# Attention and mixture-of-experts block: the causal mask of the maximum pass moves from TensorE to VectorE

## The chip, the cores and the metric

The kernel runs on one core of a Trainium2 chip. The time is device microseconds (us) for one execution of the whole program on that core. TensorE is called PE below (PEld is its weight load), VectorE DVE, ScalarE ACT, GpSimd POOL; SP is the engine that issues most of the transfers.

## The reference

A transformer block over x of 8 batches, 512 tokens and 128 channels: layer norm, attention with 16 heads of 8 channels, output projection, layer norm and residual; then layer norm, a router that picks 2 of 16 experts, experts of hidden size 64 and a shared expert, layer norm and residual. All arrays are float32. What the change touches is the softmax of the attention:

```python
scores = jnp.einsum('bqhd,bkhd->bhqk', q, k) * attn_scale[0]
mask = _chunk_mask(T, CHUNK)
scores = jnp.where(mask[None, None], -jnp.inf, scores)
attn = jax.nn.softmax(scores, axis=-1)
out = jnp.einsum('bhqk,bkhd->bqhd', attn, v).reshape(B, T, C)
```

In tiles of 128 queries by 128 keys the mask allows every key tile to the right of the diagonal, forbids every one to the left, and on the diagonal tile allows a part, in chunks of 64. So a query tile `t` needs the 512 - 128t keys from its own tile to the end.

## The kernel before

The program first runs the attention of all batches, then the experts of all batches. The 16 heads of a batch are worked in four groups `g` of four heads, so the attention has 32 groups. One group has two passes over its scores.

The **maximum pass** computes scores with queries on the partitions and takes each row's maximum over the keys. It is cut into the six units of `MAX_UNITS`: query tile 0 by two heads, twice; tile 1 by two heads, twice; tiles 2 and 3 with all four heads. `scores(b, g, u)` on PE puts a unit into `ps_a[u % 2]` (two buffers of two banks) by a matmul for each bank and then adds the mask of the diagonal tile by a second matmul for each bank: the identity (`ident_bf`) times `mask_bf`, both bfloat16, accumulated over the first 128 columns of every head. `maxima(b, g, u)` on DVE takes the negated maximum of the unit's heads with one `tensor_reduce` into `negmax`, and counts up `maxes_done`. PE waits on `maxes_done` of the unit two before, since that frees the buffer.

When the six maxima of a group are there, `split_shift` on POOL splits them into a high and a low part, `shift_rows` on PE transposes these and `place_shift` on ACT writes them as eight further rows of the query operand `qd`. The key operand `km` has the constant 1 in these rows (`shape_constants`, copied in by `clear_operand`), so that the second pass gets scores minus maximum out of the same matmul.

The **second pass** (`scores_T` on PE, 11 units of `EXP_UNITS` through the two banks of `ps_b`) computes the transposed scores, ACT takes their exponential (L747), POOL zeroes the forbidden parts, and `values` on PE multiplies by the values.

All engines run orders written out by hand. `iteration` on PE interleaves, for group `g`, the second pass of that group, `values` of the group before, and, by `units_ahead`, the units 3, 4, 5 of the next group and 0, 1, 2 of the one after it. Between these stand the steps of the batch before (transposes, output projection) and of the batch after (projections). `iteration` on DVE goes through the same six units `m` and has the batch's other vector work behind them: `norm_stats` (L891, L895), `normalise` (L901), `split_lo` (L914), `split_qk_lo` (L921), `normalise_o` (L941, L943) and `add_bo` (L949). Of these, `norm_stats(1, ...)` and `normalise(1, ...)` of the attention output have `inverse_deviation(1, ...)` on POOL (L1248, L1251) between them, which in POOL's order stands behind `split_shift` of the next group.

Of the kernel before, what the change touches and what calls it, by code (L numbers as in the profile page):

```python
# [33 lines left out]
BF16 = mybir.dt.bfloat16  # L34
# [4 lines left out]
P = 128  # L39
# [82 lines left out]
def shape_constants():  # L122

    c = np.zeros((P, NCONST), np.float32)
    c[:, IDENT:IDENT + P] = np.eye(P)
    q, k = np.arange(P)[:, None], np.arange(P)[None, :]
    allowed = (k // CHUNK > q // CHUNK) | ((k // CHUNK == q // CHUNK) & (k <= q))
    c[:, MASK:MASK + P] = np.where(allowed, 0.0, MASKED)
    for p in range(NP - 1):
        for col in range(P):  # L130
            for half in range(2):
                c[half * E + 2 * p + col // INTER, SEL + p * P + col] = 1.0
    c[:, TRI:TRI + EG * EG] = (np.arange(EG)[None, :] < np.arange(EG)[:, None]).astype(np.float32).reshape(1, -1)
    c[:, REV:REV + E] = E - np.arange(E)
    for j in range(HG):
        c[ROWS + j, ONES + j] = c[ROWS + HG + j, ONES + j] = 1.0
    return c


def block_kernel(nc, x, w_attn, cols, w13, w2, b13, gate_w, rows, be2, const, out):  # L140
    ctx = ExitStack()
    with ctx:
        def sb(name, shape, dt=F32):
            return ctx.enter_context(nc.sbuf_tensor(name, shape, dt))
# [7 lines left out]
        ident_bf = sb("ident_bf", [P, P], BF16)  # L152
        mask_bf = sb("mask_bf", [P, P], BF16)
# [30 lines left out]
        negmax = sb("negmax", [P, 2, NT, HG])  # L184
# [81 lines left out]
        xf_in = [sem("xf_in0"), sem("xf_in1")]  # L266
        wait_carrier = [sem("wait_carrier_dve"), sem("wait_carrier_pool")]
# [118 lines left out]
        def _(pe):  # L386
# [34 lines left out]
            def scores(b, g, u):  # L421
# [14 lines left out]
                for bank, js in zip(banks, heads_of):  # L436
                    nc.tensor.matmul(bank[:, :, 0:width], qd[0:ROWS, g, P * t:P * t + P],  # L437
                                     km[0:ROWS, g, js[0]:js[-1] + 1, P * t:T], start=True, stop=False)
                for bank, js in zip(banks, heads_of):
                    last = nc.tensor.matmul(bank[:, :, 0:P], ident_bf[:, :],  # L440
                                            mask_bf[:, :].unsqueeze(1).broadcast_to([P, len(js), P]),
                                            start=False, stop=True)
# [142 lines left out]
            pe.wait_ge(small_hi, 3)  # L585
# [123 lines left out]
        def _(act):  # L709
# [101 lines left out]
            nc.scalar.activation(ident_bf[:, :], cst[:, IDENT:IDENT + P], ACT.Identity).then_inc(small_hi, 1)  # L811
            nc.scalar.activation(mask_bf[:, :], cst[:, MASK:MASK + P], ACT.Identity).then_inc(small_hi, 1)
            nc.scalar.activation(col[:, 5:6], col[:, 0:1], ACT.Identity, scale=col[:, 4:5]).then_inc(small_hi, 1)
            split_hi(use_number(None, "xT"), xnT_hi[:, :], 0.0, xT_hi)
            act.wait_ge(small_hi, 3)
# [71 lines left out]
        def _(dve):  # L887
# [37 lines left out]
            def maxima(b, g, u):  # L925
                t, heads = MAX_UNITS[u]
                n = b * G + g
                if u == 0 and not (isinstance(n, int) and n < 2):
                    dve.wait_ge(shift_split, n - 1)
                dve.wait_ge(scores_ready, n * NU + (u + 1))  # L930
                width = T - P * t
                pitch = 512 if width > 256 else width
                src = ps_a[u % 2][:, 0:len(heads) * pitch].rearrange("p (h k) -> p h k", k=pitch)[:, :, 0:width]
                nc.vector.tensor_reduce(negmax[:, g % 2, t, heads[0]:heads[0] + len(heads)], src, AX.X, ALU.max,  # L934
                                        negate=True).then_inc(maxes_done, 1)
# [198 lines left out]
            nc.vector.memset(halfneg[:, :], -0.5).then_inc(half_set, 1)  # L1134
            dve.wait_ge(x_first, 16)
# [102 lines left out]
        def _(pool):  # L1238
# [43 lines left out]
            def split_shift(b, g):  # L1282
# [6 lines left out]
                src = negmax[:, g % 2, :, :]  # L1289
# [143 lines left out]
```

## Time and profile before

| | us |
|---|---|
| median of 3 runs | 656.36 |
| lowest, highest | 651.88, 657.89 |
| profiled execution, its own time | 655.15 |
| span of its instructions | 653.3 |
| PE busy | 596.8 |
| DVE busy | 474.3 |
| ACT busy | 361.6 |
| POOL busy | 305.6 |

The span is what the trace covers, from the first to the last instruction; the profiled execution's own time is 1.85 us longer. Matmuls overlap each other in the records, so that a PE shown busy can still have free time; the chain of waits shows it better. `place_shift` (L735) runs once for each group, and its starts are used below to cut the attention into windows of one group each: in the batch shown they are at 285.27, 297.63, 311.00, 322.86 and 334.56 us. The first two of the 32 such starts are at 37.92 and 47.14 us, the last at 419.77 us.

### The profile page before, as it was taken

The page shows a single profiled execution, that of the slowest core. Times are in us where ns is not written, and L with a number is a line of the kernel's source. Part 1 is how long each engine was busy: PE and PEld are TensorE (multiplying, and loading weights), DVE is VectorE, ACT ScalarE, POOL GpSimd, SP SyncE. Part 2 cuts the span into 40 slices and gives each one's busy share as a digit, 9 for nine tenths or more (in the row PEclk, how much of TensorE's full clock was granted, in tenths as well). Part 3 has the DMA queues.
Part 4 walks back from the last instruction along what each step waited for, and adds up shares of the span by engine and source line. Part 5 has one row for each costly group of instructions (what it writes and reads, how often), then busy time and mean ns, then how long its engine had stood idle before and what let it go on. Part 6 is the DMA issues. An engine that isn't in the chain of part 4 may idle for free.

```text
span 653.3 us, 12439 instructions
## 1 busy us (share of the span) xinstructions
PE 596.8 (91%) x3688; PEld 389.6 (60%) x3688; DVE 474.3 (73%) x949; ACT 361.6 (55%) x641; POOL 305.6 (47%) x449
## 2 busy tenths in 40 slices
PE   2589999999999999999999999878998879999993
PEld 2355556556556656656656656445876557787772
DVE  3685666886876867877876778894687986767764
ACT  2056666666556656666666666544456345555451
POOL 5713534534633632642642543442474435656553
PEclk9678999999989989999999999969999999999997
DMA  8320210220220210221221223000102011011001
GB/s 270 86 42 15 51 34 16 53 64 15 51 63 5 57 34 32 50 43 36 48 44 36 48 44 102 2 29 4 34 1 81 0 49 49 2 48 48 16 0 33
DMA packets 20717, 28.35 MB, mean 43 GB/s; under 512 B 4272, under 2 KB 9040, under 8 KB 20560
## 3 DMA queue, kind: packets, MB, share of 16 engines
q1 hardware_dynamic: 20688, 28.00, 17.6%
q8 instruction: 14, 0.23, 0.1%
q14 instruction: 15, 0.12, 0.1%
HBM read 9.11 MB, written 6.29 MB: 24 GB/s over the span
## 4 chain that ended last, share of the span: by engine, by line
PE 69%; DVE 13%; POOL 5%; issue 5%; ACT 4%; DMA 1%; SPq 1%; POOLq 0%; ACTq 0%; DVEq 0%
PE ps_b L470 13%; PE ps_o L486 12%; PE ps_a L437 10%; PE ps_a L440 4%; PE ps_a L397 4%; DVE negmax L934 4%; PE ps_a L399 4%; PE ps_a L398 4%; PE ps_m L496 2%; POOL km L1371 2%; DVE after L901 2%; PE ps_o L397 2%; PE ps_o L398 2%; PE ps_o L399 2%; POOL rstd L1251 2%
## 5 line engine op out<-in xcount | busy, mean ns | idle before, releaser
L747 ACT ACTIVATE pt<-ps_b 128x512 f32<-128x512 f32 (+1 forms) x352 | 191.5, 558 | 129.7 <-PE ps_b L470 125.7
L934 DVE TENSOR_REDUCE negmax<-ps_a 128x2 f32<-128x1024 f32 (+2 forms) x192 | 196.9, 1040 | 49.1 <-PE ps_a L440 47.1
L470 PE MATMUL ps_b<-qd,km 104*128 104x256 f32 (+3 forms) x512 | 169.5, 391 | 5.4 <-ACT pt L747 4.3
L1371 POOL TENSOR_TENSOR km<-pt,km 128x512 fp32r<-128x512 f32 x72 | 92.9, 1291 | 91.8 <-ACT km L838 90.8
L470 PEld LDWEIGHTS ps_b<-qd,km 104*128 104x128 f32 x512 | 86.2, 197 | 75.8 <-ACT pt L747 36.9
L437 PE MATMUL ps_a<-km,qd 96*128 96x512 f32 (+1 forms) x352 | 116.2, 405 | 10.6 <-DMA km<-qk_split 7.4
L1274 POOL TENSOR_SCALAR_AFFINE_SELECT pt<-pt 64x512 f32<-64x512 f32 x128 | 88.4, 690 | 76.5 <-ACT pt L747 56.7
L486 PE MATMUL ps_o<-pt,vaug 128*32 128x512 f32 (+3 forms) x1024 | 100.9, 470 | 0.9 <-POOL pt L1279 0.9
L831 ACT ACTIVATE pt<-ps_a,b13c 128x512 f32<-128x512 f32 x72 | 49.4, 688 | 63.1 <-PE ps_a L399 62.2
L1168 DVE SCALAR_TENSOR_TENSOR pt<-ps_a,b13c,pt 128x512 f32<-128x512 f32 x64 | 47.8, 747 | 35.8 <-PE ps_b L615 31.1
L437 PEld LDWEIGHTS ps_a<-km,qd 96*128 96x128 f32 x352 | 64.1, 201 | 15.8 <-issue 7.5
L440 PE MATMUL ps_a<-mask_bf,ident_bf 128*128 128x128 bf16 (+2 forms) x352 | 64.1, 258 | 0.0
L397 PE MATMUL ps_a<-xfT_hi,w_hi 128*128 128x512 f32 x144 | 59.8, 415 | 4.2 <-DVE pt L1171 4.2
L1290 POOL TENSOR_SCALAR shift<-negmax 128x16 fp32r<-128x16 f32 x32 | 7.1, 223 | 117.1 <-DVE negmax L934 117.1
L399 PE MATMUL ps_a<-xfT_hi,w_lo 128*128 128x512 f32 x144 | 57.4, 398 | 0.0
L398 PE MATMUL ps_a<-xfT_lo,w_hi 128*128 128x512 f32 x144 | 57.3, 398 | 0.0
L838 ACT ACTIVATE km<-pt 128x512 fp32r<-128x512 f32 x72 | 44.9, 623 | 17.8 <-DVE pt L1171 17.1
L440 PEld LDWEIGHTS ps_a<-mask_bf,ident_bf 128*128 128x128 bf16 x352 | 22.4, 102 | 47.5 <-issue 47.5
L1171 DVE TENSOR_TENSOR pt<-ps_b,pt 128x512 f32<-128x512 f32 x64 | 44.3, 692 | 2.2
L486 PEld LDWEIGHTS ps_o<-pt,vaug 128*32 128x32 f32 x1024 | 21.0, 110 | 30.0 <-issue 24.3
L1279 POOL MEMSET pt<- 64x512 f32 x64 | 33.2, 518 | 9.9 <-POOL pt L1274 9.9
L397 PE MATMUL ps_o<-km,w_hi 128*128 128x512 f32 x72 | 30.0, 417 | 7.5 <-POOL km L1371 7.5
(151 smaller groups left out, 863.4 us busy)
## 6 DMA issues: line engine op xcount, KB each, us to landing
qd<-qk_split SPq DMA_DIRECT2D x32, 128.0 KB
km<-qk_split SPq DMA_DIRECT2D x128, 32.0 KB
qd<-qk_split SPq DMA_DIRECT2D x32, 64.0 KB
km<-qk_split SPq DMA_DIRECT2D x128, 16.0 KB
xfT_kept<-xfs_hi SPq DMA_DIRECT2D x8, 256.0 KB, 2.1
xfT_kept<-xfs_lo SPq DMA_DIRECT2D x8, 256.0 KB, 2.2
xfT_hi<-xfT_kept SPq DMA_DIRECT2D x8, 256.0 KB, 3.1
xfT_lo<-xfT_kept SPq DMA_DIRECT2D x8, 256.0 KB, 3.3
```

Source lines behind the costliest of these rows:

```text
L397: nc.tensor.matmul(dst, lhs_hi, rhs_hi, start=start, stop=False)
L398: nc.tensor.matmul(dst, lhs_hi, rhs_lo, start=False, stop=False)
L399: return nc.tensor.matmul(dst, lhs_lo, rhs_hi, start=False, stop=stop)
L437: nc.tensor.matmul(bank[:, :, 0:width], qd[0:ROWS, g, P * t:P * t + P], km[0:ROWS, g, js[0]:js[-1] + 1, P * t:T], start=True, stop=False)
L440: last = nc.tensor.matmul(bank[:, :, 0:P], ident_bf[:, :], mask_bf[:, :].unsqueeze(1).broadcast_to([P, len(js), P]), start=False, stop=True)
L470: last = nc.tensor.matmul(bank[:, i * width:i * width + width], km[0:ROWS_SHIFTED, g, j, P * k:P * k + P], qd[0:ROWS_SHIFTED, g, 0:width], ...
L486: last = nc.tensor.matmul(ps_o[32 * j:32 * j + VW, 0:width], vaug[:, k, HG * g + j, :], pt[:, k, j, T - width:T], start=k == NT - 1, stop= ...
L747: nc.scalar.activation(pt[:, k, heads[0]:heads[0] + len(heads), T - width:T], src, ACT.Exp).then_inc(exps_done, 1)
L831: nc.scalar.activation(silu[p % 3], ps_h1[par], ACT.Silu, bias=b13c[:, 0, p:p + 1]).then_inc(silu_done, 1)
L934: nc.vector.tensor_reduce(negmax[:, g % 2, t, heads[0]:heads[0] + len(heads)], src, AX.X, ALU.max, negate=True).then_inc(maxes_done, 1)
L1274: nc.gpsimd.affine_select(out=v, in_=v, compare_op=ALU.is_ge, fill=0.0, base=0, pattern=[[0, 2], [0, HG], [1, CHUNK]], channel_multiplier= ...
L1371: nc.gpsimd.tensor_tensor(h_lo[p % 3], hbuf[p % 3], h_hi[p % 3].bitcast(F32), ALU.subtract).then_inc(h_split, 1)
```

## The change

The two mask matmuls of a unit (one where all four heads share a bank) are gone, and with them `ident_bf` and `mask_bf`. A row `mask_row` of 512 columns in bfloat16 takes their place: the mask in its first 128 columns, zeros behind. On DVE the one `tensor_reduce` of a unit becomes one `tensor_tensor_reduce` for each head: it adds the first columns of `mask_row` to the head's scores, writes the sum back over them in `ps_a`, and leaves the maximum in `rowmax`. The maximum is no longer negated, so the constant in `km` becomes -1. DVE also counts up a semaphore once in a unit ahead of the first of these, to carry a wait.

```diff
-        c[ROWS + j, ONES + j] = c[ROWS + HG + j, ONES + j] = 1.0
+        c[ROWS + j, ONES + j] = c[ROWS + HG + j, ONES + j] = -1.0
...
-        ident_bf = sb("ident_bf", [P, P], BF16)
-        mask_bf = sb("mask_bf", [P, P], BF16)
+        mask_row = sb("mask_row", [P, T], BF16)
...
                 for bank, js in zip(banks, heads_of):
-                    nc.tensor.matmul(bank[:, :, 0:width], qd[0:ROWS, g, P * t:P * t + P],
-                                     km[0:ROWS, g, js[0]:js[-1] + 1, P * t:T], start=True, stop=False)
-                for bank, js in zip(banks, heads_of):
-                    last = nc.tensor.matmul(bank[:, :, 0:P], ident_bf[:, :],
-                                            mask_bf[:, :].unsqueeze(1).broadcast_to([P, len(js), P]),
-                                            start=False, stop=True)
+                    last = nc.tensor.matmul(bank[:, :, 0:width], qd[0:ROWS, g, P * t:P * t + P],
+                                            km[0:ROWS, g, js[0]:js[-1] + 1, P * t:T], start=True, stop=True)
                 last.then_inc(scores_ready, 1)
...
                 dve.wait_ge(scores_ready, n * NU + (u + 1))
+                dve.sem_inc(wait_carrier[0], 1)
                 width = T - P * t
                 pitch = 512 if width > 256 else width
-                src = ps_a[u % 2][:, 0:len(heads) * pitch].rearrange("p (h k) -> p h k", k=pitch)[:, :, 0:width]
-                nc.vector.tensor_reduce(negmax[:, g % 2, t, heads[0]:heads[0] + len(heads)], src, AX.X, ALU.max,
-                                        negate=True).then_inc(maxes_done, 1)
+                for i, j in enumerate(heads):
+                    row_scores = ps_a[u % 2][:, i * pitch:i * pitch + width]
+                    last = nc.vector.tensor_tensor_reduce(
+                        row_scores, row_scores, mask_row[:, 0:width], 1.0, MASKED, ALU.add, ALU.max,
+                        accum_out=rowmax[:, g % 2, t, j:j + 1])
+                last.then_inc(maxes_done, 1)
...
-                src = negmax[:, g % 2, :, :]
+                src = rowmax[:, g % 2, :, :]
```

On DVE, at the unit of query tile 2 that belongs to group 2 of a batch (behind `add_bo`, ahead of the statistics of the attention output), stood:

```order
L949 TENSOR_TENSOR after<-ps_m,row 128x512 [waits misc_ready]
L930 REGISTER_ALU
L934 TENSOR_REDUCE negmax<-ps_a 128x4 [waits scores_ready]
L891 BN_STATS bst<-after 128x6 [waits misc_evacuated]
L891 BN_STATS bst<-after 128x6 x3
```

and now stands:

```order
L949 TENSOR_TENSOR after<-ps_m,row 128x512 [waits misc_ready]
L926 REGISTER_ALU
L932 ISA ps_a,rowmax<-ps_a,mask_row 128x256 [waits scores_ready]
L932 ISA rowmax 128x1
L932 ISA ps_a,rowmax<-ps_a,mask_row 128x256
L932 ISA rowmax 128x1
L932 ISA ps_a,rowmax<-ps_a,mask_row 128x256
L932 ISA rowmax 128x1
L932 ISA ps_a,rowmax<-ps_a,mask_row 128x256
L932 ISA rowmax 128x1
L887 BN_STATS bst<-after 128x6 [waits misc_evacuated]
L887 BN_STATS bst<-after 128x6 x3
```

Each `tensor_tensor_reduce` is two instructions, one over the head's columns and one that writes the 128x1 maximum; nothing else on DVE changes its place. On PE, at the last two units of a group with the projection between them, stood:

```order
L437 MATMUL ps_a<-km,qd 128x512
L437 MATMUL ps_a<-km,qd 128x512
L440 MATMUL ps_a<-mask_bf,ident_bf 128x2x128 x2
L397 MATMUL ps_m<-xnT_hi,wa_hi 128x512 [waits misc_evacuated]
L398 MATMUL ps_m<-xnT_lo,wa_hi 128x512
L399 MATMUL ps_m<-xnT_hi,wa_lo 128x512
```

and now stands:

```order
L437 MATMUL ps_a<-km,qd 128x512
L437 MATMUL ps_a<-km,qd 128x512
L397 MATMUL ps_m<-xnT_hi,wa_hi 128x512 [waits misc_evacuated]
L398 MATMUL ps_m<-xnT_lo,wa_hi 128x512
L399 MATMUL ps_m<-xnT_hi,wa_lo 128x512
```

The mask matmuls drop out and what followed them moves up; a group loses 11 of them.

## Rows read from the trace of the kernel before

**Rows 1.** The page: tenths in 40 slices, the granted clock, and the chain by line.

```profile
PE   2589999999999999999999999878998879999993
...
PEclk9678999999989989999999999969999999999997
...
PE 69%; DVE 13%; POOL 5%; issue 5%; ACT 4%; DMA 1%; SPq 1%; POOLq 0%; ACTq 0%; DVEq 0%
PE ps_b L470 13%; PE ps_o L486 12%; PE ps_a L437 10%; PE ps_a L440 4%; PE ps_a L397 4%; DVE negmax L934 4%; PE ps_a L399 4%; PE ps_a L398 4%; PE ps_m L496 2%; POOL km L1371 2%; DVE after L901 2%; PE ps_o L397 2%; PE ps_o L398 2%; PE ps_o L399 2%; POOL rstd L1251 2%
```

**Rows 2.** Who waited for whom, whole span: us in total, times, longest.

```profile
DVE negmax L934 <- PE ps_a L440: 47.1, 69, 3.3
...
PEld ps_a L437 <- DVE negmax L934: 5.8, 12, 0.9
...
PE ps_a L437 <- DVE negmax L934: 3.0, 8, 0.7
```

**Rows 3.** Busy time in the four windows of one batch.

```profile
285.27:297.63 12.36, 11.90 (x91) 7.08 (x89) 9.16 (x20) 7.98 (x15) 4.94 (x12) 1.00 0.28 74
297.63:311.00 13.37, 13.35 (x98) 8.38 (x98) 9.30 (x17) 8.29 (x15) 4.43 (x9) 1.00 0.00 0
311.00:322.86 11.86, 11.86 (x93) 7.24 (x91) 9.03 (x21) 7.57 (x14) 6.34 (x12) 1.00 0.30 58
322.86:334.56 11.70, 11.45 (x88) 6.80 (x88) 10.74 (x23) 7.60 (x14) 7.09 (x12) 1.00 0.24 42
sum 49.29, PE 48.55 PEld 29.51 DVE 38.23 ACT 31.44 POOL 22.79; mean PE 12.14 PEld 7.38 DVE 9.56 ACT 7.86 POOL 5.70
```

**Rows 4.** The chain of waits from 311 to 326 us: start, us, what.

```profile
311.89 0.13 PE ps_a L440 x2
...
316.92 0.25 PE ps_a L440 x2
317.19 1.22 DVE negmax L934
...
319.72 0.59 DVE negmax L934
...
321.67 1.03 POOL rstd L1251
...
324.54 1.13 DVE negmax L934
...
325.72 0.45 PE ps_a L437
```

**Rows 5.** Timeline of DVE in the same batch: start, us, merged instructions, idle time before.

```profile
318.33 0.86 DVE L891 BATCH_NORM_STATS2 bst<-after 128x6 f32<-128x128 f32 x4
319.34 0.38 DVE L895 BATCH_NORM_AGGREGATE mv<-bst 128x2 f32<-128x6 f32 x4
...
332.51 2.36 DVE L934 TENSOR_REDUCE negmax<-ps_a 128x2 f32<-128x1024 f32 x2
```

**Rows 6.** Groups of DVE instructions by shape, whole span: busy, mean ns | idle.

```profile
L934 DVE TENSOR_REDUCE negmax<-ps_a 128x2 f32<-128x1024 f32 x64 | 76.6, 1219 | 16.8 <-PE ps_a L440 16.6
...
L934 DVE TENSOR_REDUCE negmax<-ps_a 128x2 f32<-128x768 f32 x64 | 60.1, 951 | 9.1 <-PE ps_a L440 7.8 <-issue 0.9
...
L1171 DVE TENSOR_TENSOR pt<-ps_b,pt 128x512 f32<-128x512 f32 x64 | 44.3, 692 | 2.2
...
L895 DVE BATCH_NORM_AGGREGATE mv<-bst 128x2 f32<-128x6 f32 x128 | 12.2, 157 | 4.7 <-DVE bst L891 1.2
...
L943 DVE TENSOR_TENSOR after<-ps_m,rsum 128x128 f32<-128x128 f32 x32 | 9.3, 292 | 1.1
...
L891 DVE BATCH_NORM_STATS2 bst<-after 128x6 f32<-128x128 f32 x32 | 6.9, 278 | 0.0
```

**Rows 7.** Timeline of DVE in the prologue, the nine units ahead of the first group.

```profile
26.43 3.52 DVE L934 TENSOR_REDUCE negmax<-ps_a 128x2 f32<-128x1024 f32 x3 [3.30 <-PE ps_a L440]
...
34.50 3.52 DVE L934 TENSOR_REDUCE negmax<-ps_a 128x2 f32<-128x1024 f32 x3 [0.96 <-PE ps_a L440]
```

More of the change, by code:

```diff
@@ L183, in block_kernel @@
         vraw = sb("vraw", [P, NT, C])
-        negmax = sb("negmax", [P, 2, NT, HG])
+        rowmax = sb("rowmax", [P, 2, NT, HG])
         shift = sb("shift", [P, NT, 2 * HG])
@@ L266, in block_kernel @@
         xf_in = [sem("xf_in0"), sem("xf_in1")]
+        mask_cleared, masked_written = sem("mask_cleared"), sem("masked_written")
         wait_carrier = [sem("wait_carrier_dve"), sem("wait_carrier_pool")]
@@ L584, in _ @@
             project_tokens(use_number(None, "v"), 2, xnT_hi, xnT_lo)
-            pe.wait_ge(small_hi, 3)
+            pe.wait_ge(small_hi, 2)
             pe.wait_ge(misc_evacuated, len(STAGE))
@@ L810, in _ @@
             act.wait_ge(const_in, 80)
-            nc.scalar.activation(ident_bf[:, :], cst[:, IDENT:IDENT + P], ACT.Identity).then_inc(small_hi, 1)
-            nc.scalar.activation(mask_bf[:, :], cst[:, MASK:MASK + P], ACT.Identity).then_inc(small_hi, 1)
+            act.wait_ge(mask_cleared, 1)
+            nc.scalar.activation(mask_row[:, 0:P], cst[:, MASK:MASK + P], ACT.Identity).then_inc(small_hi, 1)
             nc.scalar.activation(col[:, 5:6], col[:, 0:1], ACT.Identity, scale=col[:, 4:5]).then_inc(small_hi, 1)
             split_hi(use_number(None, "xT"), xnT_hi[:, :], 0.0, xT_hi)
-            act.wait_ge(small_hi, 3)
+            act.wait_ge(small_hi, 2)
             read_qk(0, use_number(None, "q"), 0)
@@ L1134, in _ @@
             nc.vector.memset(halfneg[:, :], -0.5).then_inc(half_set, 1)
+            nc.vector.memset(mask_row[:, P:], 0.0).then_inc(mask_cleared, 1)
             dve.wait_ge(x_first, 16)
```

## The prediction

> **What bounds the kernel now.** I read the page first. PE is nine tenths busy through the attention and stands on 69% of the chain that ended last; the mask matmuls, L440, are 4% of it, some 26 us, and the maxima on DVE, L934, another 4% [rows 1]. So both things that the change trades are on the path. Then the waits: over the whole span PE waited only 3.0 us for a maximum and its weight loads 5.8 us, while DVE waited 47.1 us for scores [rows 2]. On average DVE has slack. The average hides where it is. Cut by group, the four windows of a batch last 12.36, 13.37, 11.86 and 11.70 us, and DVE is busy in them for 9.16, 9.30, 9.03 and 10.74 us: in the last one it is idle for 0.96 us alone [rows 3]. The chain shows the same place: from 317.19 to 325.7 us it leaves PE and runs through a maximum, the statistics, another maximum, POOL's inverse deviation, the normalisation and a third maximum, until PE may go on at 325.72 [rows 4]. There DVE already sets the pace.
>
> **Removed on PE.** The chain gives a pair of narrow mask matmuls 0.13 us and the pair of the unit with 256 keys 0.25 us [rows 4]. A group has four units of the first kind; the last unit's single matmul has as many columns as the pair at 0.25, so I take 0.25 for it too: 4 x 0.13 + 2 x 0.25 = 1.0 us for each group, 4.0 for each batch. If PE alone set the pace the windows would last 11.36, 12.37, 10.86 and 10.70 us.
>
> **Added on DVE.** Both forms read the same columns: 2 x 1024 + 2 x 768 + 1024 + 512 = 5120 for each group. From 768 to 1024 columns the reduce grows from 951 to 1219 ns [rows 6], so 1.047 ns a column and 5.36 us for the columns. What changes is the fixed part, six times before and 16 times now, and 16 accumulator writes of one element besides. Back to back the fixed part is small: two reduces of 1024 take 2.36 us together and one takes 1.22, so starts are 1.14 apart, and 1.14 - 1.07 leaves 0.07 us. Four statistics take 0.86 us where one is 0.28, starts 0.19 apart, 0.06 more than their 128 columns; four aggregates of six columns take 0.38 where one is 0.157, starts 0.07 apart [rows 5, 6]. Before, then, a group's maxima hold DVE for 5.36 + 6 x 0.07 = 5.8 us.
>
> The new operation stands nowhere in the trace. Its lower end: each of the 32 instructions starts as closely behind the other as those do, 5.36 + 32 x 0.07 = 7.6 us, 1.8 more for each group. Its upper end: nothing overlaps. An addition out of PSUM takes 692 ns with 512 columns and 292 with 128 [rows 6]; on the line between, 559 with 384 and 425 with 256, four of each make 7.87 us, and 16 writes at the 157 ns of an aggregate 2.5, together 10.4 us, 4.6 more. A gain is excluded, as there are more instructions over the same columns. I take the main instruction at 0.07, since every DVE operation that follows another here overlaps its tail, and the write at 0.11, midway between 0.07 and 0.157, because it can't deliver before the last column has passed: 5.36 + 16 x 0.18 = 8.2 us, 2.4 more for each group.
>
> [...]
>
> **What that makes of a batch.** DVE then needs 9.16 + 2.4 = 11.6, 11.7, 11.4 and 13.1 us in the four windows, against 11.36, 12.37, 10.86 and 10.70 of PE. DVE overtakes PE in three of the four. It won't be gapless either: it takes turns with PE over two buffers, and where it was the tight engine it still idled 0.96 us [rows 3]. With that idle time in every window DVE's windows last 12.5, 12.7, 12.4 and 14.1, sum 51.7 against 49.3, +2.4 us a batch. With it in the last window alone and the others at the larger of the two engines, 11.6 + 12.4 + 11.4 + 14.1 = 49.5, +0.2. I take the middle, +1.3 us. Past the first, which belongs to the prologue, there are 30 windows between two starts of `place_shift`, 7.5 batches: +10 us, from +2 to +18.
>
> Who waits for whom then: `maxima` of a unit ends later, PE's `scores` of the unit two later waits for it, and behind this stand in PE's queue the second pass's matmuls, for which ACT waits, and `values`. On the chain of [rows 4] the unit of tile 2 grows by 4 x 0.18 - 0.07 = 0.65 us, the unit of tile 3 by as much, the two-head unit by 0.3; POOL's shift and inverse deviation come behind them. POOL and ACT have room (ACT is busy for 8.3 us of a window at most, POOL for 7.1) [rows 3] and no queue is passed. DVE's added semaphore step is the sequencer's and hides behind the running operation.
>
> **The prologue.** Nine units run with nothing else to hide behind, from 26.43 to 38.0 us [rows 7]. DVE's share of them becomes 8.2 + 2 x (1.07 + 0.36) + (0.80 + 0.36) = 12.3 us against 11.6 elapsed: +1, from -1 to +3. The memset of `mask_row` and the one conversion less on ACT lie under the input transfers and cost nothing; were they uncovered, they would be under a microsecond.
>
> **The sum** is 655.15 (the profiled execution) + 10 + 1 = 667 us, or about 1.6% over the median of 656.36. The profiled execution is 1.2 us below that median, well inside the 6 us between the runs. About 1% either way is what a measurement here can tell from no change.
>
> **Rivals.**
>
> *The accumulator write is cheap and DVE just fits (0.25).* At 1.8 us more for each group, DVE needs 11.0, 11.1, 10.8 and 12.5 us. Without idle time the windows are 11.4, 12.4, 10.9 and 12.5, sum 47.1, -2.2 a batch and -16 us; with 0.96 each, 11.9, 12.4, 11.8 and 13.5, sum 49.5, +2. The middle is -7 us, 648; the ends are 639 and 658. For it speak the 0.07 us gaps of every other operation [rows 5]; against it the dense window, which DVE overfills even so. [...]
>
> *The masks were all that mattered (0.04).* If DVE's added time were hidden everywhere, each batch would lose 4.0 us: 655 - 30 = 625. The last window speaks against it, with 0.96 us of room [rows 3].
>
> *Nothing overlaps (0.21).* If the write waits for the operation before it and the next operation for the write, a group costs 4.6 us more. DVE needs 13.8, 13.9, 13.6 and 15.3 us, sum 56.6, +7.3 a batch and +55 us; with 0.96 idle in each, 60.5, +11.2 and +84. That is 710 to 740 us, say 725. It decides from the point at which the fixed part of an operation with its write exceeds about 0.22 us (9.30 + 16 x 0.22 - 0.42 reaches the 12.37 of PE in the second window), where DVE leads in all windows even without idle time. The mechanism lies in one place, between the two instructions of L932. For it speaks that no operation with an accumulator is in the trace; against it, that all others overlap.
>
> *The clock.* It is granted in full in all four windows [rows 3], the page shows it lower at the start and at the turn to the experts [rows 1]. If PE waits more, it could fall here too. I give this no price of its own; the upper side of the range holds a few us of it.
>
> **How the numbers follow.** The forecast has 0.50 and its own range, from the write at 0.07 with full idle time to the write at 0.157 (3.2 more for each group, sum up to 54.8, +41 us), is 657 to 697. Faster than 649.8: most of the second case and half of the first rival, 0.17. Within 1%, 649.8 to 662.9: the rest of that rival and a quarter of the forecast, 0.26. Slower: 0.57. A range of 641 to 712 leaves out the 625, the tip of the cheap case and most of the costly one, 0.2 in all.
>
> **What the changed profile would show.** L440 is gone, and PE busy is lower by the masks' share. L932 has rows of 512 columns near 0.69 us, and rows of one element; their starts give the fixed part, 0.18 us by me, 0.14 by the first rival, 0.3 or more by the costly one. DVE is above nine tenths in the attention slices, PE waits on `rowmax` for tens of us in place of 9, and the last window of a batch is longer than the 11.7 of before, about 14. The experts take the same time. I am wrong if the columns themselves run slower (writing into the bank that is read), or if the fixed part is 0.14 or less and PE still doesn't wait.

## Result and the profile after

The changed kernel takes 659.17 us (median of 13 runs, 657.12 to 662.05) against 653.11 us of the kernel before, measured beside it (13 runs, 651.17 to 657.89): the ratio is 1.0095, 95% interval 1.007 to 1.0121. It is about 1% slower, at the bound between a loss and no change. Three executions, one of experiment 3 and two of experiment 4, took over 1.5% more than the fastest of their kernel, at a granted clock of 0.931 to 0.933 where the medians of the two are 0.952 and 0.954, and the ratios in this document leave them out. Both traces, of single executions, differ by 4.0 us of span, 653.3 and 657.3.

Busy time by engine, from the page of the changed kernel (before, PE had 596.8 and DVE 474.3 us):

```profile
PE 579.9 (88%) x3336; PEld 381.5 (58%) x3336; DVE 514.6 (78%) x1782; ACT 358.3 (55%) x640; POOL 305.4 (46%) x449
```

Cut at the starts of `place_shift` as before, a batch in which the granted clock never fell looks like this (busy time of PE, PEld, DVE, ACT, POOL, then the granted clock):

```profile
285.63:298.48 12.85, 11.07 (x80) 6.60 (x78) 11.31 (x50) 7.77 (x16) 4.94 (x12) 1.00 0.27 71
298.48:311.37 12.89, 12.78 (x88) 7.95 (x88) 10.60 (x41) 8.26 (x15) 4.43 (x9) 1.00 0.00 0
311.37:323.32 11.95, 11.08 (x82) 6.72 (x80) 10.17 (x45) 7.46 (x14) 5.94 (x12) 1.00 0.30 58
323.32:335.01 11.69, 10.55 (x77) 6.46 (x76) 11.44 (x51) 7.49 (x15) 7.41 (x13) 1.00 0.24 42
sum 49.38, PE 45.49 PEld 27.73 DVE 43.52 ACT 30.98 POOL 22.71; mean PE 11.37 PEld 6.93 DVE 10.88 ACT 7.75 POOL 5.68
```

Against [rows 3] PE lost 3.1 us of busy time, DVE gained 5.3, and the batch is as long as it was, 49.38 against 49.29. The first window grew by 0.5, the second shrank by 0.5. The dense last one stayed at 11.69, but DVE's idle time in it went from 0.96 to 0.25 us.

The new operation in the trace of the changed kernel, under the trace's names for its two instructions: first the groups of DVE by shape (busy, mean ns of one), with the first instruction at 512 columns and with all 512 reads of the accumulator into `rowmax`, then DVE's timeline at the two-head unit ahead of the normalisation in the stretch of [rows 4]:

```profile
L932 DVE CUSTOM_DVE_ANT_0 ps_a<-ps_a,mask_row 128x512 f32<-128x512 f32 x128 | 85.3, 719 | 8.1 <-PE ps_a L437 6.2 <-issue 1.6 <-DVE vraw L985 0.2
L932 DVE DVE_READ_ACCUMULATOR2_ANT rowmax<- 128x1 f32 x512 | 72.2, 141 | 0.0
```

```profile
322.20 0.69 DVE L932 CUSTOM_DVE_ANT_0 ps_a<-ps_a,mask_row 128x512 f32<-128x512 f32 x1
322.81 0.14 DVE L932 DVE_READ_ACCUMULATOR2_ANT rowmax<- 128x1 f32 x1
322.81 0.73 DVE L932 CUSTOM_DVE_ANT_0 ps_a<-ps_a,mask_row 128x512 f32<-128x512 f32 x1
323.45 0.14 DVE L932 DVE_READ_ACCUMULATOR2_ANT rowmax<- 128x1 f32 x1
```

The durations (719 and 141 ns) look as if nothing overlapped. The starts say otherwise: the next head's operation starts at the very time at which the accumulator is read, 0.64 us behind its predecessor's start (322.81 to 323.45; other such pairs lie 0.65 apart), for 512 columns that take 0.54 at the 1.047 ns each of the prediction. So the fixed part of a head, read included, is about 0.11 us.

The waits that answer to [rows 2], and those of PE for the exponentials:

```profile
POOL shift L1291 <- DVE rowmax L932: 136.3, 32, 11.0
...
PEld ps_b L466 <- ACT pt L743: 52.7, 92, 1.2
...
PEld ps_a L437 <- DVE rowmax L932: 33.1, 29, 1.7
...
DVE ps_a L932 <- PE ps_a L437: 25.7, 49, 3.5
PE ps_a L437 <- DVE rowmax L932: 22.3, 24, 1.5
```

PE and its weight loads now wait 55 us for maxima in place of 9, and DVE 26 us for scores in place of 47. The loads of the second pass wait 52.7 us for ACT, in a kernel in which ACT's work is unchanged (before, these loads waited 36.9 us).

**Where the 4.0 us of the trace are.** The first `place_shift` comes 1.7 us earlier (36.2 against 37.9 us), the 30 windows from there to the one before last take 371.8 against 369.7 us, the last window 15.5 against 12.2, and the experts behind it 233.8 against 233.5. The start is no gain of the change: the first maximum already starts 1.9 us earlier (24.50 against 26.43 us). The clean batches account for 7.5 x 0.09 = 0.7 of the 30 windows' 2.1 us. The rest has the clock in it:

```profile
132.86:147.02 14.16, 12.67 (x80) 7.38 (x78) 11.55 (x50) 7.98 (x15) 4.93 (x12) 0.88 0.25 65
408.02:423.52 15.50, 13.45 (x76) 8.01 (x73) 11.36 (x46) 7.40 (x14) 4.47 (x10) 0.78 0.01 2
```

The first is the same window as the 12.85 above in another batch, with the clock granted at 0.50 for a quarter of it (0.50 in every slice from 137.11 to 139.94 us), 0.88 over the whole: 1.3 us for this dip. The second is the last window, with 0.78 against 1.00 before.

### The profile page after: what moved, and what is told of

Same layout as the page of the kernel before. It is cut to its first block, busy times and chain, and to the rows that moved or that the text cites. A ratio compares the mean times of both kernels' runs of the same rounds, so it can differ in the third digit from the quotient of the medians.

```text
span 657.3 us, 12748 instructions
## 1 busy us (share of the span) xinstructions
PE 579.9 (88%) x3336; PEld 381.5 (58%) x3336; DVE 514.6 (78%) x1782; ACT 358.3 (55%) x640; POOL 305.4 (46%) x449
## 4 chain that ended last, share of the span: by engine, by line
PE 57%; DVE 18%; issue 9%; ACT 6%; POOL 5%; SPq 1%; DMA 1%; DVEq 0%; ACTq 0%; POOLq 0%
PE ps_b L466 10%; PE ps_o L482 10%; PE ps_a L437 8%; DVE ps_a L932 6%; PE ps_a L397 4%; PE ps_a L399 4%; PE ps_a L398 4%; PE ps_m L492 2%; POOL km L1372 2%; ACT pt L743 2%; PE ps_o L397 2%; DVE rowmax L932 2%; PE ps_o L398 2%; PE ps_o L399 2%; DVE bst L887 2%
## 5 line engine op out<-in xcount | busy, mean ns | idle before, releaser
L743 ACT ACTIVATE pt<-ps_b 128x512 f32<-128x512 f32 (+1 forms) x352 | 188.4, 558 | 138.7 <-PE ps_b L466 135.7
L932 DVE CUSTOM_DVE_ANT_0 ps_a<-ps_a,mask_row 128x256 f32<-128x256 f32 (+3 forms) x512 | 236.4, 521 | 30.0 <-PE ps_a L437 25.7
L466 PE MATMUL ps_b<-qd,km 104*128 104x256 f32 (+3 forms) x512 | 162.1, 377 | 7.4 <-ACT pt L743 5.2
L437 PE MATMUL ps_a<-km,qd 96*128 96x512 f32 (+1 forms) x352 | 120.2, 418 | 29.1 <-DVE rowmax L932 22.3
L466 PEld LDWEIGHTS ps_b<-qd,km 104*128 104x128 f32 x512 | 88.8, 201 | 89.7 <-ACT pt L743 52.7
L482 PE MATMUL ps_o<-pt,vaug 128*32 128x512 f32 (+3 forms) x1024 | 102.5, 476 | 2.1 <-POOL pt L1280 2.1
L932 DVE DVE_READ_ACCUMULATOR2_ANT rowmax<- 128x1 f32 x512 | 72.2, 141 | 0.0
L1291 POOL TENSOR_SCALAR shift<-rowmax 128x16 fp32r<-128x16 f32 x32 | 7.4, 230 | 136.3 <-DVE rowmax L932 136.3
L482 PEld LDWEIGHTS ps_o<-pt,vaug 128*32 128x32 f32 x1024 | 21.0, 110 | 42.5 <-issue 36.2
L1252 POOL TENSOR_TENSOR rstd<-ve,halfneg 128x4 f32<-128x4 f32 x32 | 32.6, 1019 | 2.7
```

Of the source, the lines that this page charges most:

```text
L437: last = nc.tensor.matmul(bank[:, :, 0:width], qd[0:ROWS, g, P * t:P * t + P], km[0:ROWS, g, js[0]:js[-1] + 1, P * t:T], start=True, stop= ...
L466: last = nc.tensor.matmul(bank[:, i * width:i * width + width], km[0:ROWS_SHIFTED, g, j, P * k:P * k + P], qd[0:ROWS_SHIFTED, g, 0:width], ...
L482: last = nc.tensor.matmul(ps_o[32 * j:32 * j + VW, 0:width], vaug[:, k, HG * g + j, :], pt[:, k, j, T - width:T], start=k == NT - 1, stop= ...
L743: nc.scalar.activation(pt[:, k, heads[0]:heads[0] + len(heads), T - width:T], src, ACT.Exp).then_inc(exps_done, 1)
L932: last = nc.vector.tensor_tensor_reduce(row_scores, row_scores, mask_row[:, 0:width], 1.0, MASKED, ALU.add, ALU.max, accum_out=rowmax[:, g ...
```

## Experiments

Each kernel's clean batch, four windows at a granted clock of 1.00, is the finest reading: in the middle of the attention the clean windows of one trace that stand at the same place in their batches agree within 0.05 us. Ratios are to the kernel before.

**1. The masks left out on PE, DVE as before.** The maximum is taken over masked keys too; in exact arithmetic the softmax doesn't depend on which value is subtracted, and in floating point it works as long as no masked score lies so far above the allowed ones that their exponentials vanish.

```diff
-                    nc.tensor.matmul(bank[:, :, 0:width], qd[0:ROWS, g, P * t:P * t + P],
-                                     km[0:ROWS, g, js[0]:js[-1] + 1, P * t:T], start=True, stop=False)
-                for bank, js in zip(banks, heads_of):
-                    last = nc.tensor.matmul(bank[:, :, 0:P], ident_bf[:, :],
-                                            mask_bf[:, :].unsqueeze(1).broadcast_to([P, len(js), P]),
-                                            start=False, stop=True)
+                    last = nc.tensor.matmul(bank[:, :, 0:width], qd[0:ROWS, g, P * t:P * t + P],
+                                            km[0:ROWS, g, js[0]:js[-1] + 1, P * t:T], start=True, stop=True)
```

> The kernel before with the mask matmuls of the maximum pass left out and nothing in their place: the maximum is taken over the masked keys too (the mask of the second pass stays). It prices what PE gives up when DVE pays nothing. Theory A (the gain on PE is real and the DVE work gives it back): the windows of a batch without a clock dip fall from 49.3 us to about 45.5, and the whole by 22 to 30 us, 1.034 to 1.045 times faster. Theory B (the masks were mostly hidden behind waits of PE, so there was little to give back): less than 8 us.

Measured: 644.88 us (four runs, 639.89 to 647.62), ratio 0.985 (0.9781 to 0.9919). That is 9 us, between the two theories. Its clean batch:

```profile
277.84:289.84 12.00, 11.07 (x80) 6.59 (x78) 9.38 (x20) 7.76 (x15) 4.93 (x12) 1.00 0.29 76
289.84:302.74 12.90, 12.79 (x88) 7.96 (x88) 9.22 (x17) 8.26 (x16) 4.44 (x9) 1.00 0.00 0
302.74:313.67 10.93, 10.81 (x82) 6.71 (x80) 8.78 (x20) 7.46 (x14) 5.93 (x12) 1.00 0.30 59
313.67:325.22 11.55, 10.54 (x77) 6.46 (x76) 10.50 (x24) 7.49 (x15) 7.48 (x13) 1.00 0.26 46
sum 47.38, PE 45.21 PEld 27.73 DVE 37.88 ACT 30.98 POOL 22.79; mean PE 11.30 PEld 6.93 DVE 9.47 ACT 7.75 POOL 5.70
```

The matmuls stood on the chain with 1.0 us a window, and taking them out returns 0.36, 0.47, 0.93 and 0.15: 1.91 of 4.0 us. Only the third window gives nearly all of it. What is late next stands in the chain of the second window (start, us, what):

```profile
289.94 0.67 PE ps_m L492 x4
...
290.64 0.27 DVE rsum L937
...
290.93 0.30 DVE after L939
...
291.28 0.66 PE ps_m L492 x4
...
301.36 0.26 ACT pt L743
...
302.10 0.47 ACT o_raw L748
```

In the second window of [rows 3] the chain was PE alone, but for 0.2% of issue:

```profile
by line: PE ps_b L470 24.9%; PE ps_o L486 20.2%; PE ps_a L437 17.8%; PE ps_m L496 15.6%; PE ps_a L440 7.3%; PE ps_b L453 4.0%; PE ps_m L397 4.0%; PE ps_m L398 3.5%; PE ps_m L399 3.4%; issue 0.2%
```

Now PE's transposes wait until DVE has emptied their one bank `ps_m`, and the window closes over ACT. Over the whole span the loads of the second pass wait more for ACT, and those of the maximum pass more for DVE, though neither works more:

```profile
PEld ps_b L466 <- ACT pt L743: 53.2, 91, 1.2
...
PEld ps_a L437 <- DVE negmax L930: 17.1, 20, 1.2
...
PE ps_a L437 <- DVE negmax L930: 10.0, 15, 1.0
```

Before, the waits of these loads for ACT were 36.9 us. The mask matmuls had filled time in which PE would have waited anyway.

**2. Both: the masks on PE and the new operation on DVE** (with zeros in all of `mask_row`).

```diff
-                    last = nc.tensor.matmul(bank[:, :, 0:width], qd[0:ROWS, g, P * t:P * t + P],
-                                            km[0:ROWS, g, js[0]:js[-1] + 1, P * t:T], start=True, stop=True)
+                    nc.tensor.matmul(bank[:, :, 0:width], qd[0:ROWS, g, P * t:P * t + P],
+                                     km[0:ROWS, g, js[0]:js[-1] + 1, P * t:T], start=True, stop=False)
+                for bank, js in zip(banks, heads_of):
+                    last = nc.tensor.matmul(bank[:, :, 0:P], ident_bf[:, :],
+                                            mask_bf[:, :].unsqueeze(1).broadcast_to([P, len(js), P]),
+                                            start=False, stop=True)
...
-            nc.vector.memset(mask_row[:, P:], 0.0).then_inc(mask_cleared, 1)
+            nc.vector.memset(mask_row[:, :], 0.0).then_inc(mask_cleared, 1)
```

> The changed kernel with the mask matmuls put back on PE and a mask row of zeros on DVE: only the DVE side of the change. Theory A: DVE's 1.4 us more for each group make PE wait wherever DVE was tight, 20 to 40 us slower than the kernel before. Theory B (neither side counts for much): under 8 us slower.

Measured: 670.03 us (four runs, 665.76 to 670.13), ratio 1.0214 (1.0152 to 1.0277), 16 us slower, again between the two theories. Its clean batch:

```profile
244.00:257.16 13.16, 12.20 (x91) 7.09 (x89) 11.29 (x48) 7.99 (x15) 4.96 (x12) 1.00 0.26 70
257.16:270.62 13.46, 13.44 (x98) 8.35 (x98) 10.53 (x41) 8.30 (x15) 4.45 (x9) 1.00 0.00 0
270.62:283.11 12.49, 12.14 (x93) 7.25 (x91) 10.32 (x46) 7.58 (x15) 6.13 (x12) 1.00 0.30 56
283.11:295.32 12.21, 11.42 (x88) 6.79 (x87) 11.66 (x51) 7.60 (x14) 7.23 (x13) 1.00 0.22 39
sum 51.32, PE 49.20 PEld 29.47 DVE 43.81 ACT 31.47 POOL 22.77; mean PE 12.30 PEld 7.37 DVE 10.95 ACT 7.87 POOL 5.69
```

With the other three this makes a square, in us of a clean batch:

| | masks on PE | no masks on PE |
|---|---|---|
| one reduce for a unit | 49.29 | 47.38 |
| one operation for a head | 51.32 | 49.38 |

Removing the masks is worth 1.91 and 1.94 us, the DVE side costs 2.03 and 2.00. Over a batch the two add up and cancel within 0.1 us. That is the whole result of a clean batch. Theory A's signs hold on both sides; its sizes hold on neither. The windows, in us, show that the two are not independent:

| | 1st | 2nd | 3rd | 4th |
|---|---|---|---|---|
| masks left out, DVE as before | -0.36 | -0.47 | -0.93 | -0.15 |
| masks left out, DVE side changed | -0.31 | -0.57 | -0.54 | -0.52 |
| DVE side, masks on PE | +0.80 | +0.09 | +0.63 | +0.51 |
| DVE side, no masks on PE | +0.85 | -0.01 | +1.02 | +0.14 |

In the third and the fourth window each side is worth about 0.4 us more or less depending on the other. That these differences cancel in the sum of a batch may be chance: the square shows that the sums add up, not that the two sides never meet.

**3. The split by heads alone**: 16 reduces in place of 6, without accumulator reads and without writing back.

```diff
-                src = ps_a[u % 2][:, 0:len(heads) * pitch].rearrange("p (h k) -> p h k", k=pitch)[:, :, 0:width]
-                nc.vector.tensor_reduce(negmax[:, g % 2, t, heads[0]:heads[0] + len(heads)], src, AX.X, ALU.max,
-                                        negate=True).then_inc(maxes_done, 1)
+                for i, j in enumerate(heads):
+                    last = nc.vector.tensor_reduce(negmax[:, g % 2, t, j:j + 1],
+                                                   ps_a[u % 2][:, i * pitch:i * pitch + width], AX.X, ALU.max,
+                                                   negate=True)
+                last.then_inc(maxes_done, 1)
```

> The kernel before with one reduce for each head in place of one for each unit, 16 for 6 in a group, the mask matmuls kept: the split by heads without accumulator writes and without the write back into PSUM. At 0.07 us for each further instruction DVE gets 0.7 us more for each group, half of the 1.4 of the changed kernel. Theory A: 7 to 18 us slower. Theory B, or DVE costs only past a threshold that this does not reach: within 4 us.

Measured: 660.88 us (656.36 to 666.49), ratio 1.010 (1.0063 to 1.0136). That is 6.5 us, just under A's 7 and above B's 4. Its clean batch:

```profile
131.99:144.68 12.69, 12.18 (x91) 7.08 (x89) 10.31 (x30) 7.98 (x15) 4.93 (x12) 1.00 0.28 73
144.68:158.05 13.37, 13.35 (x98) 8.38 (x98) 9.78 (x27) 8.29 (x15) 4.43 (x9) 1.00 0.00 0
158.05:169.92 11.87, 11.87 (x93) 7.24 (x91) 9.51 (x30) 7.57 (x14) 6.11 (x12) 1.00 0.30 58
169.92:182.06 12.14, 11.44 (x88) 6.80 (x88) 11.22 (x35) 7.60 (x14) 7.29 (x13) 1.00 0.23 41
sum 50.07, PE 48.83 PEld 29.50 DVE 40.83 ACT 31.44 POOL 22.76; mean PE 12.21 PEld 7.37 DVE 10.21 ACT 7.86 POOL 5.69
```

DVE is busy for 2.6 us more and the batch is 0.78 longer. In the full DVE side it was 5.6 and 2.03. So over a batch DVE work turns into time at 0.30 to 0.36 us for each us. This is a mean of windows that behave differently. The second window takes 0.48 us more of DVE here for nothing, and 1.2 us more in experiment 2 for 0.09. The third takes 0.48 for 0.01 us and 1.3 for 0.63, so its room ends in between. The first and the fourth pay from the start, the fourth 0.44 us for 0.48. Some 40% of what the DVE side costs comes from the split alone.

**4. Earlier release of the buffers** in the changed kernel.

```diff
-                if not (isinstance(b, int) and b == 0 and g == 0 and u < 2):
-                    pe.wait_ge(maxes_done, n6 - 1)
+                waits = not (isinstance(b, int) and b == 0 and g == 0 and u < 2)
+                freed = b * (G * 2 * NU) + (g * 2 * NU + 2 * u) - 2
+                if waits:
+                    pe.wait_ge(maxes_done, freed - 1)
...
+                    if i == 1 and waits:
+                        pe.wait_ge(maxes_done, freed)
...
-                last.then_inc(maxes_done, 1)
+                    if (i + 1) % max(1, len(heads) // 2) == 0 and (u < NU - 1 or i == len(heads) - 1):
+                        last.then_inc(maxes_done, 1 if u < NU - 1 else 2)
```

> The changed kernel in which DVE frees the first bank of a unit when its heads are done, and PE waits for each bank apart; the same work on every engine. PE waits 55 us for maxima in the changed kernel. If these waits are the turn-taking over two buffers (theory A), the earlier release takes away a third to a half of them and the kernel is 5 to 15 us faster than the changed one, so at or below the kernel before. If DVE is simply too busy in these windows, the waits stay and the time is within 3 us of the changed kernel.

Measured: 654.67 us (646.68 to 658.16), ratio 0.9986 (0.9948 to 1.0023), 4.5 us below the changed kernel's first series, short of A's 5 to 15 and over the other case's 3. The waits decide against A: PE's and PEld's waits for maxima hardly fell, from 55 to 48 us:

```profile
PE ps_a L441 <- DVE rowmax L936: 17.9, 31, 1.4
...
PEld ps_a L441 <- DVE rowmax L936: 30.5, 40, 1.8
```

Its clean batch is 49.21 us, 0.17 less. Coarse release is not what makes PE wait; DVE comes late to the unit as a whole. The other 3 us or so of the difference aren't in the clean batches, and what they are isn't shown.

**5. The exponentials halved**, with and without the masks. Half of the probabilities then keep the constant 1, so these two kernels leave out a part of the computation and only price ACT's time. The edit of both, in `exponentials`:

```diff
-                src = ps_b[exp_bank(v)][:, 0:len(heads) * width].rearrange("p (h q) -> p h q", q=width)
-                nc.scalar.activation(pt[:, k, heads[0]:heads[0] + len(heads), T - width:T], src, ACT.Exp
+                src = ps_b[exp_bank(v)][:, 0:len(heads) * width].rearrange("p (h q) -> p h q", q=width)[:, :, width // 2:]
+                nc.scalar.activation(pt[:, k, heads[0]:heads[0] + len(heads), T - width + width // 2:T], src, ACT.Exp
...
+            nc.vector.memset(pt[:, :, :, :], 1.0)
```

> The kernel before with every exponential of ACT over the second half of its query columns alone (the other half keeps a constant put there once ahead of the first group); nothing else is changed, masks stay on PE. It is the base for the next kernel. Theory A (without the masks PE waits for ACT's exponentials instead, since the second pass has two banks): alone it makes a clean batch 1 to 3 us shorter, because the waits of PE for ACT, 4.9 us in a batch, go. Theory B (PE's waits for ACT cost nothing): no change in the windows.

> The kernel with the half exponentials, and the mask matmuls of the maximum pass left out as well. Theory A: with ACT out of the way the masks are worth more than the 1.9 us of a clean batch that they were worth with the full exponentials, 3 to 4 us, except in the window where DVE is tight. Theory B (the other half of the masks' 4.0 us was hidden behind something else, DVE's maxima above all): again about 1.9 us.

Measured: 646.86 us (646.39 to 649.23), ratio 0.9899 (0.9862 to 0.9935), with masks; 632.36 us (631.64 to 636.12), ratio 0.9682 (0.9629 to 0.9735), without. Their clean batches:

```profile
sum 48.84, PE 48.33 PEld 29.41 DVE 38.25 ACT 23.62 POOL 22.77; mean PE 12.08 PEld 7.35 DVE 9.56 ACT 5.91 POOL 5.69
```

```profile
sum 46.54, PE 44.84 PEld 27.82 DVE 37.88 ACT 23.58 POOL 22.85; mean PE 11.21 PEld 6.95 DVE 9.47 ACT 5.89 POOL 5.71
```

With the masks in place, half the exponentials shorten the clean batch by 0.45 us, less than the 1 to 3 of its theory A. The masks are worth 2.30 us here where they were worth 1.91. The direction is A's, the size is nearer to B's: ACT's work hid 0.4 of the missing 2.1 us. The chain of experiment 1 points at DVE (its maxima, and `ps_m`) for the other 1.7; no run here takes them apart, so this part is not shown. The waits for ACT are a poor guide to what ACT costs: with half of the work the loads of the second pass still wait 33.9 us for it with the masks and 45.6 without, where it was 36.9 and 53.2.

**6. POOL's inverse deviation ahead of the split**, without masks and in the changed kernel.

```diff
+                    if g == 2 and tail:
+                        inverse_deviation(1, b - 1)
                     if follower(b, g, stage):
                         split_shift(*follower(b, g, stage))
                     if g == 0:
                         place_v(b, G - 1, v_number)
-                    if g == 2 and tail:
-                        inverse_deviation(1, b - 1)
```

> The kernel without the mask matmuls (the maximum taken over the masked keys too), with POOL's inverse deviation of the attention output moved ahead of the split of the next group's maxima. The statistics are there half a microsecond before those maxima, so DVE gets its deviation about 0.5 to 1 us earlier, in the stretch where the chain runs through DVE and POOL. If that chain sets the pace there, 0.3 to 1 us less for each batch, 2 to 8 us in all against the kernel without masks, so 636 to 643; if DVE's own work sets it, nothing.

> The changed kernel with the same move on POOL. If the chain over POOL sets the pace of the dense stretch, 0.3 to 1 us less for each batch, 2 to 8 us in all against the changed kernel; if DVE's own work fills the stretch (it is busy for 11.4 of 11.7 us in the last window), under 2 us.

Measured: 638.07 us (631.72 to 640.66), ratio 0.9742 (0.969 to 0.9794), without masks, the fastest here of the kernels that do the whole computation, and within the 636 to 643 us expected if the chain over POOL sets the pace; 652.44 us (647.4 to 656.99), ratio 0.9979 (0.9946 to 1.0012), in the changed kernel, where it can't be told from the kernel before. The two last windows of the clean batches:

```profile
295.43:306.90 11.47, 10.78 (x80) 6.61 (x79) 9.31 (x21) 7.48 (x15) 6.76 (x13) 1.00 0.31 58
306.90:317.54 10.64, 10.64 (x78) 6.58 (x77) 9.88 (x23) 7.50 (x15) 6.59 (x12) 1.00 0.27 48
```

```profile
305.14:317.18 12.04, 11.03 (x80) 6.60 (x79) 10.27 (x45) 7.46 (x14) 6.73 (x13) 1.00 0.30 57
317.18:328.59 11.41, 10.66 (x78) 6.58 (x77) 11.25 (x51) 7.49 (x14) 6.71 (x12) 1.00 0.24 43
```

Without masks the dense window falls by 0.91 us to PE's own pace (busy 10.64 of 10.64) and the one ahead of it gives back 0.54: 0.38 for a batch. In the changed kernel it is 0.28 against 0.09, 0.19 for a batch, because there DVE's own work fills the window. So the stretch of [rows 4] was bound by the chain over POOL as long as DVE had room, and mostly by DVE after the change. The clean batches give 7.5 x 0.19 = 1.4 us in the changed kernel, the second case of the expectation (under 2); the medians lie 6.7 us apart, the first case.

**7. The changed kernel and its swapped form again, side by side**, since 6.7 us and seven batches of 0.19 us don't match.

> The changed kernel unaltered, on the same chip and in turns with the next one. The earlier release and the move on POOL came out 4.5 and 6.7 us below its first measurement, while the clean batches of their traces are only 0.2 us shorter, 1.2 to 1.5 us in all. If the rest is real (fewer dips of the clock), this stays at 659 and the next at 652. If it is a difference between the chips or the hours of the measurements, this falls to 654 to 656 and the gap to the next closes to 1 to 3 us.

> The changed kernel with POOL's inverse deviation ahead of the split, unaltered, beside the changed kernel. Real: 652, 6 to 7 us under it. Chips or hours: 1 to 3 us under it.

Measured: 659.55 us (652.87 to 660.39), ratio 1.0064 (1.0024 to 1.0103), and 651.73 us (646.95 to 653.28), ratio 0.9961 (0.9933 to 0.9989). The difference is real, 7.8 us, and the clean windows repeat (those of the changed kernel add up to 49.37 us). Most of it lies in the attention, outside of the clean batches. From the first `place_shift` to the one before last the traces have 371.1 us in the changed kernel and 362.2 with the swap, and they had 371.8 and 364.2 in the first pair. Of these 9 and 8 us the clean batches give 1.4.

The larger part of the rest stands in windows with a lowered clock: in the stretch from the fourth window on the granted clock falls five times without the swap and three times with it, some 3 us, and the first three windows last 36.6 us against 32.9 (38.1 against 35.0 in the first pair), with one of them at a clearly lower clock without the swap (0.75 against 1.00, and 0.86 against 1.00 in the first pair). The last window is no shorter in a clear way (15.5 against 14.3 us, and 15.5 against 17.2 in the first pair). The span from the last `place_shift` to the end, which holds the end of the last batch's attention and all experts, is 235.5 against 230.6 us, and was 233.8 against 231.5. These are single executions, and that the swap is what keeps the clock up is not shown; nor is what it does to the last span.

## Why the prediction was wrong

The forecast was 667 us, 11 over the median it was given; the loss is 6.1 us. The sign was right and the range held the time, but not by the forecast's mechanism. For a batch it had -4.0 us on PE and +5.3 on DVE, together +1.3; experiments 1 and 2 have -1.9 and +2.0, together +0.1. Two errors of 2.1 and 3.3 us nearly cancel. In the clean batches 0.7 of the forecast 10 us came true, and the rest of the loss stands in terms that the forecast left without a price. That sign and range held was luck. The sum itself has a slip: 655.15 + 10 + 1 is 666, not 667.

*Removed on PE: the step that failed.* I read 1.0 us of masks for each window off the chain and set PE's own pace at 11.36, 12.37, 10.86 and 10.70 us. Experiment 1 has DVE untouched and reaches 12.00, 12.90, 10.93 and 11.55. The masks are 4.0 us of the chain and worth 1.91. An operation on the chain was worth its duration only where nothing else was nearly as late: of 1.0 us a window 0.93 came back in the third and 0.15 in the fourth. I asked what was late next on DVE alone, and not on ACT or at the single bank `ps_m`, though the trace before had a sign of it, if a poor one: 36.9 us of loads waiting for ACT. Experiment 5 gives ACT 0.4 of the missing 2.1 us; which of DVE's operations hold the rest is not shown. The reading of [rows 4], that DVE already sets the pace there, also missed an order that could be changed: without the masks, with one step of POOL moved, the last window falls to 10.64 us, PE's own pace as I had forecast it (10.70), with DVE busy for 9.88 of them.

*Added on DVE: mis-sized.* The fixed part of a head with its read was taken at 0.18 us and measured 0.11 (0.65 - 0.54). A group's maxima cost 16 x 0.11 - 0.42 = 1.3 us more, not 2.4, and DVE's busy time agrees, 5.3 us a batch. It lies below even my lower end of 0.14, because I let the read take 0.07 of its own, where the next operation starts together with it. It isn't quite free: an operation of 512 columns that starts together with a read lasts 0.73 us, one that doesn't 0.69. In the trace neither instruction waits for the end of the row before it: the read starts at 322.81, when the operation before it has a row until 322.89, and the next head starts with it. That every DVE operation overlaps the tail of the one before goes too far: the aggregates of [rows 5] start 0.15 us behind the end of the statistics that they read. DVE's added semaphore step shows no time where one unit follows another (at 296.32 us of the changed kernel's trace the next unit starts together with the last read), and some 0.04 behind the four aggregates, from whose first start the unit is 0.34 us away (295.02 to 295.36) where it was 0.30.

*What that makes of a batch: wrong in form.* I treated each window as closed and gave the larger engine's time plus 0.96 us of idle time. Measured were 12.85, 12.89, 11.95 and 11.69. The dense window, forecast at 14.1, didn't grow at all: its idle time fell to 0.25 us, and the window behind it, the first of the next batch, has DVE busy for 2.15 us more. With the right price for DVE my formula gives 11.4, 12.4, 10.9 and 12.1 without idle time and 11.5, 12.4, 11.3 and 13.0 with it, 47.4 in the middle, 1.9 us less than before: with the prologue's +1 it would have forecast a gain of 13 us. The real batch is 0.1 longer. Over a batch a third of DVE's added time comes through and half of what PE gives up, and by window it is anything from nothing to nearly all (experiments 2 and 3). DVE is busy for 88% of a clean batch, not above nine tenths.

*The prologue.* +1 forecast for the units ahead of the first group, and from the first maximum to the first `place_shift` the traces have 11.74 us against 11.49: +0.25, inside the range given. The 1.9 us by which the trace of the changed kernel is earlier arise ahead of the first maximum and belong to the single execution: the changed kernel with the swap starts its first maximum at 24.56 us in one trace and at 26.13 in the other. The clock isn't the reason. The granted clock was 0.50 there in the trace before and 1.00 in that of the changed kernel, but the swapped kernel's first trace has 0.50 too (20 to 35 us) and needs the same 11.74 us.

*The clock.* I gave it no price. In the stretch from 85 to 385 us the granted clock is 0.99 in the trace before and 0.97 in both traces of the changed kernel, and PE is busy for 296 and 279 of the 300 us:

```profile
85.00:385.00 300.00, 279.11 (x1901) 169.62 (x1900) 258.10 (x1071) 186.23 (x349) 135.17 (x258) 0.97 0.19 41
```

Cut into windows, the dips of this stretch can be counted. Before there are two, in windows of 13.95 us where the clean one has 12.36: 3.2 us. In the changed kernel there are five, of 1.0 to 1.5 us each (windows of 14.16, 13.86, 13.12 and 13.64 together, 12.99 and 13.05 us): 6.2 us. The difference of 3 us is most of the trace's loss of 4.0. The last window has a part of it too: 13.60 us with both, at full clock, so 1.4 us of its 3.3 are DVE's, and up to 1.9 are the clock's. Against these stand the earlier start, and 1.5 us that the changed kernel gains in the six windows ahead of the last, its dip left aside.

The kernels fall in two camps: in the same stretch of their attention all four with the masks on PE were granted 0.99 or 1.00, all eight traces without them 0.96 to 0.98. These are single executions, but the medians over the whole program point the same way: the granted clock is 0.961 in the 63 runs of the kernel before that stand beside the experiments, and 0.939 and 0.943 in the two series of the changed kernel, where experiment 2, with the masks, has 0.958; with half the exponentials it is 0.976 with the masks and 0.967 without. Experiment 1 has 0.940, and its 1.91 us a batch would be 14 us where 9 were measured. So the clock gives back a part of what leaving out PE's matmuls gains; the two go together in three pairs of kernels that differ in the masks, and what about the masks holds the clock is not shown.

*The rivals.* The cheap accumulator read is what happened, at a price even lower than its own, and yet it didn't bring its time, for the reason above. The costly one is refuted by the 0.11 us. That the masks were all that mattered is refuted by experiment 2, where DVE's side costs 2.0 us a batch. The experts take the same time, as forecast.

## What to carry to other kernels

The time of an operation on the chain was a ceiling here for what its removal returned: look, in the same stretch, for every buffer that its engine shares with others, and ask of each how late its owner would be without it. To price an operation, take the distance between starts, not durations: the tail of one lay under the next in every series of one operation here (reduces of 1024 columns 1.14 us apart with rows of 1.22, heads of 512 columns 0.65 apart with rows of 0.73). A share such as "a third of DVE's time comes through" is a mean over windows with different limits; where the edit lands decides. Before moving a mask to a cheaper engine, ask whether the pass needs it: here the maximum could do without, as long as masked scores don't tower over the allowed ones, and with one step moved on POOL the kernel is 2.6% faster.

## What the runs showed of the hardware

In the trace of the changed kernel the accumulator read of this DVE operation has a row of 141 ns (mean of 512), but the next operation is recorded as starting with it and lasts only 0.04 us longer (0.73 against 0.69 us for 512 columns). The fixed part of the pair is 0.11 us (0.65 from start to start, less 0.54), where reduces that follow each other have 0.07 (1.14 less 1.07, in the trace before). The operation reads and writes the same PSUM buffer, `ps_a`, at about 1.05 ns a column (0.65 against 0.38 us between starts for 512 and 256 columns); the plain reduce has 1.047.
